# TensorE turns the identity matrix during five long waits, and three helpers name their semaphores in another order

## The chip, the cores and the metric

The kernel runs on all 8 cores of one Trainium2 chip, every core with the same program and the same full problem. The metric is the device time of the slowest core, in microseconds (us). PE is TensorE, DVE is VectorE, ACT is ScalarE, POOL is GpSimd.

## The reference

The reference is two transformer-like blocks over 1024 tokens of 128 features, each of the form x = x + attention(layernorm(x)) + feed-forward(layernorm(x)). Only these parts matter here:

```python
xn = _layernorm(x, axis=-1)
x = x + L0_attn(xn) + L0_ffn(xn)      # 8 causal softmax heads of 64, rms norm, sigmoid gates; r * relu(k)^2 W_v
xn = _layernorm(x, axis=-1)
x = x + L1_attn(xn) + L1_ffn(xn)      # gated delta rule, 4 heads of 32; feed-forward 128-512-128, binarised weights
...
# the recurrence of L1_attn, per token
state = a4 * (state - b4 * erase) + b4 * write
read = jnp.einsum('bhvk,bhk->bhv', state, qt)
```

## The kernel before

The 1024 tokens are 8 tiles of 128. The program is written by hand, one instruction stream for each engine, with semaphores between them. No scheduler moves anything: the order of the work on an engine is the order of the code, with tables of slot numbers (`QUAD`, `FRONT`, `SOLVE_ROWS`) that say at which slot of the attention loop a piece of other work stands.

**Start.** SyncE issues all loads. TensorE turns (transposes) the three 128x128 feed-forward weights (`w3`, L960), then the first four tiles of the normalised tokens (`turn(0)`, L969 and L975), and projects them to queries, keys and values (`project`, L1059, and `values`, L1011). DVE's copy of the turned tokens (`TT`, L1635) stands between `turn(0)` and the first projection.

**Attention.** 32 pairs of heads (8 tiles times 4 pairs). For each pair TensorE makes the scores (L1485, L1488), DVE their maxima (L2092), ACT the exponentials (L927), TensorE turns them (`turn_part`, L1468), DVE and ACT copy the turned weights out (L1970, L918), and TensorE multiplies them with the values (L1501). At the end of a tile, `turn_scales` (L1519) turns the scales `gsb` that DVE made (L2075). `attention_out` (L1535) applies the output weights. The second block's first half of the tokens (`s` = 0 below) is worked on in gaps of this loop.

**Last stage** (`after_attention`). It interleaves the second block's two halves: `f_xn(1)` turns the normalised tokens of the second half (L1094), `f_qkv(1)` projects them (L1106), DVE and POOL do a convolution, `b_w` (L1217) applies the inverted triangular system `Tx` of the first half, `b_state` (L1299) is the chain of 32 block states, one short product and one DVE addition (L1907) each, and `b_ffn_out` (L1174) and `f_hidden` (L1134) are the feed-forward work between its steps. DVE inverts the triangular systems row by row (L1988, L1992); the rows of half 1 stand in DVE's order around the first state additions.

A helper `wait(s, names...)` waits until each named event of half `s` has happened. PSUM has eight banks, `bank(0)` to `bank(7)`; which work owns which bank at which time is written out by hand, and waits such as `Pc_ready` or `x1_done` say that the last reader of a bank is done.

Of the kernel before, what the change touches and what calls it, by code (L numbers as in the profile page):

```python
# [13 lines left out]
P = 128  # L14
# [8 lines left out]
def build(nc, A, out):  # L23
# [3 lines left out]
    TILES = NT  # L27
# [11 lines left out]
    SUB = 32  # L39
# [11 lines left out]
    with ExitStack() as ctx:  # L51
# [903 lines left out]
        def _(pe):  # L955

            pe.wait_ge(S("ident_set"), 1)
            pe.wait_ge(S("w3_loaded"), 48)
            for i in range(3):
# [125 lines left out]
            def f_xn(s):  # L1085
                wait(s, "xn1_ready")
                if s == 0:
                    pe.wait_ge(S("l1_loaded"), 16 * L1_LOADS)
                    pe.wait_ge(S("l1_zero"), 1)
                    pe.wait_ge(S("bin_turned"), 2)  # L1090
                else:
                    wait(s - 1, "Pc_ready")
                for g in range(CH):
                    ins = pe.transpose(bank(6)[:, g * P:(g + 1) * P], xn1[:, g, :], ident[:, :])  # L1094
                ins.then_inc(S("xn1_turned"), 1)
# [145 lines left out]
            def b_w(s, p, halves=(0, 1)):  # L1241
                wait(s, "Rv_ready")
                for x in halves:
                    c = "ab"[x]
# [48 lines left out]
            def b_state(s, n):  # L1293
                if n == 0:
                    wait(s, "Ax_ready", "Ax_lower_ready", "Bc_ready")
                    pe.wait_ge(S("back_zero"), 5)
# [140 lines left out]

            turn(0)
            pe.wait_ge(S("TT_ready"), 1)  # L1440
            pe.wait_ge(S("wqk_loaded"), 32)
# [16 lines left out]
            def turn_part(p, hh, part):  # L1458
                pe.wait_ge(S("exp_done"), 2 * p + hh + 1)
                if hh:  # L1460
# [3 lines left out]
                elif p:  # L1464
                    pe.wait_ge(S("PTb_copied"), parts_before(p - 1) + part + 1)
                first, last = part_of(p, part)
                for j in range(first, last):
# [39 lines left out]
            def turn_scales(tile):  # L1507
                pe.wait_ge(S("gs_ready"), tile + 1)
                before = (("xT_ready", 2), ("V_even", 4), ("fo_ready", 2), ("q_placed", 2 * PAIRS))
                if tile < 4:  # L1510
                    pe.wait_ge(S(before[tile][0]), before[tile][1])
                else:
# [3 lines left out]
                    else:  # L1516
                        pe.wait_ge(S("kk_read"), 1)
                for pair in range(PAIRS):
                    ins = pe.transpose(bank(6)[:, pair * P:(pair + 1) * P],  # L1519
# [719 lines left out]
```

## Time and profile before

| | |
|---|---|
| median of 3 timed runs | 368.25 us (367.45 to 368.62) |
| the profiled execution, its own time | 367.54 us |
| span of its slowest core (core 5) | 365.7 us |
| spans of the 8 cores | 358.5 to 365.7 us |
| mean granted TensorE clock of the cores | 0.873 to 0.891 of full speed |
| PE busy on core 5 | 283.5 us, 78% of the span |
| DVE busy | 234.9 us, 64% |
| ACT busy | 148.8 us, 41% |

### The profile page before, as it was taken

The numbers are of one execution on the slowest core, as the hardware profiler recorded it, in microseconds if no ns is written. First come the engines' busy times: TensorE is split into PE (matmuls) and PEld (weight loads), VectorE is DVE, ScalarE is ACT, GpSimd is POOL, SyncE is SP. The second block draws the span as 40 slices with busy tenths as digits, with TensorE's granted clock in tenths as the row PEclk, the third lists the DMA queues.
The fourth block names the chain that finished last, engine by engine and source line by source line (L and its number), as shares of the span: only waits on it lengthen the run. The fifth ranks groups of instructions, "written<-read, shape, count | busy, mean of one in ns | idle before, by whom it ended". The sixth has DMA issues, their size and how long they took to land.

```text
span 365.7 us, 6780 instructions; the slowest of 8 cores (358.5 to 365.7 us)
## 1 busy us (share of the span) xinstructions
PE 283.5 (78%) x2647; PEld 205.3 (56%) x2647; DVE 234.9 (64%) x502; ACT 148.8 (41%) x332; POOL 83.3 (23%) x81
## 2 busy tenths in 40 slices
PE   0598789796898989878699998528768718996963
PEld 0345465463555765656487776515767516895952
DVE  2435734756454566886866669585999798544563
ACT  1224433434343665467534455409372620702011
POOL 1200300008410001815604005010747940000000
PEclk9999758789699999989989999876969975998695
DMA  5860000000000000000000000000000000000011
GB/s 128 174 66 1 2 1 0 2 0 2 0 0 2 3 1 2 0 2 0 2 0 4 3 2 2 0 2 0 0 1 2 4 0 0 3 2 2 2 31 30
DMA packets 9792, 4.34 MB, mean 12 GB/s; under 512 B 5024, under 2 KB 9504, under 8 KB 9760
## 3 DMA queue, kind: packets, MB, share of 16 engines
q1 hardware_dynamic: 9760, 3.89, 5.4%
q8 instruction: 22, 0.36, 0.4%
q14 instruction: 10, 0.08, 0.1%
HBM read 3.37 MB, written 0.52 MB: 11 GB/s over the span
## 4 chain that ended last, share of the span: by engine, by line
PE 55%; DVE 31%; ACT 7%; issue 5%; DMA 1%; SPq 0%; DVEq 0%; ACTq 0%
PE ps_all L1501 8%; PE ps_all L1468 8%; PE ps_all L1485 7%; PE ps_all L1217 6%; PE ps_all L1059 5%; DVE terms L1988 3%; DVE nb L2092 3%; DVE cy L1772 3%; PE ps_all L1299 2%; PE ps_all L1535 2%; DVE Tt L1992 2%; DVE gsb L2075 2%; PE ps_all L1134 2%; PE ps_all L1519 2%; PE ps_all L1174 2%
## 5 line engine op out<-in xcount | busy, mean ns | idle before, releaser
L2092 DVE TENSOR_REDUCE nb<-ps_all 128x1 f32<-128x128 f32 (+7 forms) x64 | 45.3, 750 | 21.3 <-PE ps_all L1488 21.2
L1501 PE MATMUL ps_all<-PT,V 128*64 128x128 f32 x576 | 43.8, 302 | 8.9 <-ACT PT L918 8.7
L1970 DVE COPY PT<-ps_all 128x384 f32<-128x384 f32 (+3 forms) x48 | 25.2, 553 | 38.6 <-PE ps_all L1468 38.5
L927 ACT ACTIVATE Pbuf<-ps_all,nb 128x128 f32<-128x128 f32 (+7 forms) x64 | 47.0, 745 | 4.6 <-DVE nb L2092 4.6
L1468 PE MATMUL ps_all<-ident,Pbuf 128*128 128x128 f32 x288 | 47.6, 295 | 1.2 <-ACT Pbuf L927 1.2
L1501 PEld LDWEIGHTS ps_all<-PT,V 128*64 128x64 f32 x576 | 35.7, 151 | 16.7 <-issue 15.7
L918 ACT ACTIVATE PT<-ps_all 128x384 f32<-128x384 f32 (+3 forms) x48 | 22.1, 489 | 53.5 <-PE ps_all L1468 53.3
L1485 PE MATMUL ps_all<-K,Qp 64*128 64x512 f32 (+3 forms) x192 | 41.6, 539 | 0.1
L1468 PEld LDWEIGHTS ps_all<-ident,Pbuf 128*128 128x128 f32 x288 | 33.4, 149 | 8.3 <-issue 5.1
L1485 PEld LDWEIGHTS ps_all<-K,Qp 64*128 64x128 f32 x192 | 16.6, 195 | 16.8 <-issue 15.5
L1299 PE MATMUL ps_all<-St,Qp 128*128 128x32 f32 x64 | 14.1, 307 | 12.6 <-ACT Qp L817 10.0
L1299 PEld LDWEIGHTS ps_all<-St,Qp 128*128 128x128 f32 x64 | 12.3, 236 | 16.4 <-ACT Qp L817 10.3
L1907 DVE TENSOR_TENSOR St<-ps_all,Bc 128x32 f32<-128x32 f32 x32 | 6.1, 190 | 16.8 <-PE ps_all L1299 16.4
L1988 DVE TENSOR_TENSOR terms<-Tt,Lt 128x2 f32<-128x2 f32 (+14 forms) x30 | 15.9, 530 | 0.7
L1772 DVE SCALAR_TENSOR_TENSOR cy<-qkv_in,conv_w,cy 128x512 f32<-128x512 f32 x12 | 13.7, 1184 | 4.1 <-ACT qkv_in L739 4.1
L1519 PE MATMUL ps_all<-ident,gsb 128*128 128x128 f32 x32 | 6.4, 334 | 12.3 <-DVE gsb L2075 12.2
L935 ACT ACTIVATE Rn<-ps_all 128x512 f32<-128x512 f32 x8 | 4.8, 599 | 26.2 <-PE ps_all L1519 26.2
L479 POOL TENSOR_TENSOR ce<-cy 128x512 f32<-128x512 f32 x2 | 2.1, 1040 | 57.1 <-ACT cy L649 57.1
L1217 PE MATMUL ps_all<-Rv,Tx 128*128 128x128 f32 (+1 forms) x64 | 9.4, 311 | 5.8 <-DVE Tx L1863 5.8
L927 ACT ACTIVATION_READ_ACCUMULATOR Pbuf<-ps_all,nb 128x1 f32 x64 | 13.5, 212 | 0.0
L1535 PE MATMUL ps_all<-wo_sb,xT_OT 128*128 128x128 f32 x64 | 10.1, 308 | 4.3 <-ACT gam L714 2.8
L1962 DVE COPY K<-ps_all 128x512 f32<-128x512 f32 x8 | 5.5, 692 | 12.2 <-PE ps_all L1059 12.2
(252 smaller groups left out, 551.9 us busy)
## 6 DMA issues: line engine op xcount, KB each, us to landing
X<-in_L_attn_tokens_dram SPq DMA_DIRECT2D x2, 256.0 KB, 3.8
hT<-in_L_ffn_w_dram SPq DMA_DIRECT2D x2, 256.0 KB, 5.6
kqT<-in_L_attn_wv_dram SPq DMA_DIRECT2D x1, 256.0 KB, 4.5
wq_sb<-in_L_attn_wq_dram SPq DMA_DIRECT2D x1, 256.0 KB, 5.2
wk_sb<-in_L_attn_wk_dram SPq DMA_DIRECT2D x1, 256.0 KB, 6.4
wo_sb<-in_L_attn_wo_dram SPq DMA_DIRECT2D x1, 256.0 KB, 6.1
Tt<-unit_dram SPq DMA_DIRECT2D x1, 256.0 KB, 9.0
out_dram<-res SPq DMA_DIRECT2D x1, 256.0 KB, 4.2
```

The costliest lines, as they stand in the source:

```text
L918: act.activation(turned_weights(p, 1)[:, first * P:last * P], turn_bank(part)[:, 0:(last - first) * P], ACT.Copy).then_inc(S("PTb_copied"), 1)
L927: act.activation(weights_of(p, hh)[:, 0:W], heads_banks(p, hh)[:, 0:W], ACT.Exp, bias=nb[:, u:u + 1], accum_out=rs[:, u:u + 1]).then_inc(S ...
L1059: pe.matmul(bank(at + c), weights[:, 2 * pair:2 * pair + 2, :].rearrange("p h e -> p (h e)"), TT[:, half * HALF:(half + 1) * HALF], start= ...
L1217: return pe.matmul(bank(at)[:, c:c + m], lhs[:, i, :], flat[:, i * n:i * n + m], start=True, stop=True)
L1299: pe.matmul(state_bank(s), Ax[:, n % NB, n // NB, :], St[:, state_before(s, n), :], start=True, stop=True).then_inc(S(f"AS{n}_done"), 1)
L1468: ins = pe.transpose(turn_bank(part)[:, (j - first) * P:(j - first + 1) * P], weights_of(p, hh)[:, j * P:(j + 1) * P], ident[:, :])
L1485: pe.matmul(heads_banks(p, hh)[:, c * 512:c * 512 + w], Qp[r, tile, pair, :], K[r, pair, c * 512:c * 512 + w], start=True, stop=c < tile // 4)
L1501: ins = pe.matmul(bank(5)[64 * hh:64 * hh + 64, pair * P:(pair + 1) * P], V[:, j, (2 * pair + hh) * E:(2 * pair + hh + 1) * E], turned_wei ...
L1772: v.scalar_tensor_tensor(row, qkv_in[:, i, k:k + CH * P], conv_w[:, i, k:k + 1], row, ALU.mult, ALU.add).then_inc(S(f"conv{i}_{k}"), 1)
L1970: v.tensor_copy(turned_weights(p, 0)[:, first * P:last * P], turn_bank(part)[:, 0:(last - first) * P]).then_inc(S("PTa_copied"), 1)
L1988: v.tensor_tensor(part, Tt[:, 0:i, :, 0:i].rearrange("p c b j -> p b c j"), Lt[:, 0:i, :, i].rearrange("p j b -> p b j").unsqueeze(2).to_b ...
L2092: v.tensor_reduce(nb[:, u:u + 1], heads_banks(p, hh)[:, 0:W], AX.X, ALU.max, negate=True).then_inc(S("max_ready"), 1)
```

## The change

A new function `keep_busy` turns the identity matrix into a given piece of PSUM, some number of times. Nobody reads the result. It is called in these places:

- the first loads: 8 turns before the wait for the feed-forward weights, 20 before `turn(0)`, 4 between `turn(0)` and the first projection
- the last tile's scales: 30 turns before the wait for `gs_ready` of tile 7
- three waits of the last stage: 60 turns before `xn1_ready` in `f_xn(1)`, 60 before the wait for `Tx` in `b_w(0, 0, (0,))`, 60 before the wait for `Ax` in `b_state(0, 0)`

Besides, `turn_part`, `turn_scales` and `f_xn` now name the semaphore that was first last.

```diff
+            def keep_busy(at, turns):
+                for _ in range(turns):
+                    pe.transpose(at, ident[:, :], ident[:, :])
+
             pe.wait_ge(S("ident_set"), 1)
+            keep_busy(bank(1)[:, 0:P], 8)
             pe.wait_ge(S("w3_loaded"), 48)
...
             def f_xn(s):
-                wait(s, "xn1_ready")
                 if s == 0:
...
                 else:
                     wait(s - 1, "Pc_ready")
+                    pe.wait_ge(S("x1_done"), TILES)
+                    keep_busy(bank(6)[:, 0:P], 60)
+                wait(s, "xn1_ready")
...
             def b_w(s, p, halves=(0, 1)):
                 wait(s, "Rv_ready")
+                if s == 0 and halves[0] == 0:
+                    keep_busy(bank(0)[:, 0:P], 60)
...
             def b_state(s, n):
                 if n == 0:
+                    keep_busy(state_bank(s)[:, 0:SUB] if s else bank(4)[:, 0:P], 0 if s else 60)
                     wait(s, "Ax_ready", "Ax_lower_ready", "Bc_ready")
...
+            keep_busy(bank(1)[:, 0:P], 20)
             turn(0)
+            keep_busy(bank(1)[:, 0:P], 4)
             pe.wait_ge(S("TT_ready"), 1)
...
             def turn_part(p, hh, part):
-                pe.wait_ge(S("exp_done"), 2 * p + hh + 1)
                 if hh:
                     pe.wait_ge(S("PTa_copied"), parts_before(p) + part + 1)
...
+                pe.wait_ge(S("exp_done"), 2 * p + hh + 1)
...
             def turn_scales(tile):
-                pe.wait_ge(S("gs_ready"), tile + 1)
...
+                if tile == TILES - 1:
+                    pe.wait_ge(S("x1_done"), tile)
+                    keep_busy(bank(6)[:, 0:P], 30)
+                pe.wait_ge(S("gs_ready"), tile + 1)
```

How the order on TensorE moves, at three places. The waits in brackets are by semaphore name; `ident` alone on the right is a turn of the identity.

At the start, TensorE's first rows before:

```order
L960 MATMUL ps_all<-ident,qk_n 128x128 [waits w3_loaded,ident_set]
L960 MATMUL ps_all<-ident,qk_n 128x128 x2
L969 MATMUL ps_all<-ident,tok 128x128 [waits xn_ready]
L969 MATMUL ps_all<-ident,tok 128x128 x3
L975 MATMUL ps_all<-ident,tok 128x128 [waits tn_ready]
L975 MATMUL ps_all<-ident,tok 128x128 x3
L1059 MATMUL ps_all<-TT,wq_sb 128x512 [waits w3T_ready,wqk_loaded,TT_ready]
```

and of the changed kernel (its line numbers are a few higher):

```order
L959 MATMUL ps_all<-ident 128x128 [waits ident_set]
L959 MATMUL ps_all<-ident 128x128 x7
L966 MATMUL ps_all<-ident,qk_n 128x128 [waits w3_loaded]
L966 MATMUL ps_all<-ident,qk_n 128x128 x2
L959 MATMUL ps_all<-ident 128x128 x20
L975 MATMUL ps_all<-ident,tok 128x128 [waits xn_ready]
L975 MATMUL ps_all<-ident,tok 128x128 x3
L981 MATMUL ps_all<-ident,tok 128x128 [waits tn_ready]
L981 MATMUL ps_all<-ident,tok 128x128 x3
L959 MATMUL ps_all<-ident 128x128 x4
L1065 MATMUL ps_all<-TT,wq_sb 128x512 [waits w3T_ready,wqk_loaded,TT_ready]
```

The 8, 20 and 4 turns stand ahead of the weights' turn, of the tokens' first turn and of the first projection; nothing else has moved.

At the last tile of the attention, TensorE before:

```order
L1468 MATMUL ps_all<-ident,Pbuf 128x128 [waits PTb_copied,exp_done]
L1468 MATMUL ps_all<-ident,Pbuf 128x128 x3
L1519 MATMUL ps_all<-ident,gsb 128x128 [waits Pc_ready,gs_ready]
L1519 MATMUL ps_all<-ident,gsb 128x128 x3
L1468 MATMUL ps_all<-ident,Pbuf 128x128 [waits PTa_copied,exp_done]
L1468 MATMUL ps_all<-ident,Pbuf 128x128 x3
```

and of the changed kernel:

```order
L1481 MATMUL ps_all<-ident,Pbuf 128x128 [waits exp_done,PTb_copied]
L1481 MATMUL ps_all<-ident,Pbuf 128x128 x3
L959 MATMUL ps_all<-ident 128x128 [waits x1_done,Pc_ready]
L959 MATMUL ps_all<-ident 128x128 x29
L1535 MATMUL ps_all<-ident,gsb 128x128 [waits gs_ready]
L1535 MATMUL ps_all<-ident,gsb 128x128 x3
L1481 MATMUL ps_all<-ident,Pbuf 128x128 [waits exp_done,PTa_copied]
L1481 MATMUL ps_all<-ident,Pbuf 128x128 x3
```

The 30 turns stand between the end of the attention's own turns and the wait for the scales, and in `turn_part` the two semaphores have changed places.

Ahead of the chain of states in the last stage, TensorE before:

```order
L1174 MATMUL ps_all<-w2T,hT 128x128 [waits Pc_ready,h_ready]
L1174 MATMUL ps_all<-w2T,hT 128x128 x3
L1299 MATMUL ps_all<-St,Qp 128x32 [waits Bc_ready,back_zero,Ax_lower_ready,Ax_ready]
L1174 MATMUL ps_all<-w2T,hT 128x128 [waits Pc_ready,h_ready]
L1174 MATMUL ps_all<-w2T,hT 128x128 x3
L1299 MATMUL ps_all<-St,Qp 128x32 [waits state]
```

and of the changed kernel:

```order
L1182 MATMUL ps_all<-w2T,hT 128x128 x3
L959 MATMUL ps_all<-ident 128x128 x60
L1310 MATMUL ps_all<-St,Qp 128x32 [waits Bc_ready,back_zero,Ax_lower_ready,Ax_ready]
L1182 MATMUL ps_all<-w2T,hT 128x128 [waits Pc_ready,h_ready]
L1182 MATMUL ps_all<-w2T,hT 128x128 x3
L1310 MATMUL ps_all<-St,Qp 128x32 [waits state]
```

The 60 turns stand ahead of the first state's wait. Behind the first state there is one feed-forward piece (L1182, before L1174) and then the wait for the state that DVE adds.

## Rows read from the trace of the kernel before

**Rows 1.** The page: the chain that ended last, by engine.
```profile
PE 55%; DVE 31%; ACT 7%; issue 5%; DMA 1%; SPq 0%; DVEq 0%; ACTq 0%
```
**Rows 2.** Spans and mean granted clock of two of the eight cores.
```profile
core 3: 358.5 us, clock 0.890
core 5: 365.7 us, clock 0.874
```
**Rows 3.** Timeline, PE, core 5, start: start us, us, line, count, [idle before <-releaser].
```profile
7.51 0.87 PE L960 MATMUL ps_all<-ident,qk_n 128*128 128x128 f32 x3 [7.51 <-DMA qk_n<-in_L_ffn_W_v_dram]
12.45 1.12 PE L969 MATMUL ps_all<-ident,tok 128*128 128x128 f32 x4 [4.07 <-DVE tok L1624]
15.32 2.08 PE L1059 MATMUL ps_all<-TT,wq_sb 128*128 128x512 f32 x2 [0.84 <-DVE TT L1635]
18.89 1.91 PE L1059 MATMUL ps_all<-TT,wq_sb 128*128 128x512 f32 x2
25.04 1.02 PE L1059 MATMUL ps_all<-TT,wq_sb 128*128 128x512 f32 x2
25.90 1.02 PE L1059 MATMUL ps_all<-TT,wk_sb 128*128 128x512 f32 x2
29.51 0.49 PE L1485 MATMUL ps_all<-K,Qp 64*128 64x128 f32 x4
```
**Rows 4.** Timeline, PE, core 3, the same stretch.
```profile
11.07 1.11 PE L969 MATMUL ps_all<-ident,tok 128*128 128x128 f32 x4 [2.75 <-DVE tok L1624]
13.94 2.08 PE L1059 MATMUL ps_all<-TT,wq_sb 128*128 128x512 f32 x2 [0.84 <-DVE TT L1635]
26.94 0.49 PE L1485 MATMUL ps_all<-K,Qp 64*128 64x128 f32 x4
```
**Rows 5.** SyncE's timeline, and the page's DMA issues (KB, us to landing).
```profile
6.24 2.39 SPq L422 DMA_DIRECT2D wk_sb<-in_L_attn_wk_dram  x1
...
wk_sb<-in_L_attn_wk_dram SPq DMA_DIRECT2D x1, 256.0 KB, 6.4
```
**Rows 6.** Busy by stretch (PE, PEld, DVE, ACT, POOL, granted clock), and PE timeline, core 5.
```profile
38.00:41.40 3.40, 3.21 (x14) 2.05 (x15) 1.20 (x6) 0.76 (x2) 0.00 (x0) 0.50 0.02 5
41.40:44.80 3.40, 1.86 (x14) 0.90 (x13) 3.14 (x6) 1.56 (x7) 1.35 (x2) 1.00 0.00 0
...
38.19 1.11 PE L969 MATMUL ps_all<-ident,tok 128*128 128x128 f32 x4 [0.44 <-DVE tok L1624]
```
**Rows 7.** One line: ns of one, min/median/max; and timeline, PE, around the last tile.
```profile
L1468 PE MATMUL ps_all<-ident,Pbuf x288: 272/273/476, 31.8 to 232.9; 128*128 128x128 f32 x144
...
223.19 1.04 PE L1468 MATMUL ps_all<-ident,Pbuf 128*128 128x128 f32 x8
224.63 1.97 PE L1501 MATMUL ps_all<-PT,V 128*64 128x128 f32 x32 [0.40 <-ACT PT L918]
231.45 0.66 PE L1519 MATMUL ps_all<-ident,gsb 128*128 128x128 f32 x4 [3.82 <-DVE gsb L2075]
233.38 3.19 PE L1501 MATMUL ps_all<-PT,V 128*64 128x128 f32 x32
```
**Rows 8.** Timeline, PE, core 5, the three waits of the last stage.
```profile
248.22 1.11 PE L1094 MATMUL ps_all<-ident,xn 128*128 128x128 f32 x4 [7.93 <-DVE xn L1744]
268.48 3.65 PE L1217 MATMUL ps_all<-Rv,Tx 128*128 128x128 f32 x16 [5.84 <-DVE Tx L1863]
301.22 0.64 PE L1299 MATMUL ps_all<-St,Qp 128*128 128x32 f32 x2 [7.96 <-ACT Qp L817]
```
**Rows 9.** Timeline, ACT and DVE, core 5, last stage.
```profile
249.37 0.60 ACT L714 ACTIVATE x1T_last<-ps_all 128x512 f32<-128x512 f32 x1 [0.36 <-PE ps_all L1094]
...
273.01 1.44 DVE L1790 COPY tok<-ps_all 128x512 f32<-128x512 f32 x2 [0.42 <-PE ps_all L1166]
...
305.00 0.19 DVE L1907 TENSOR_TENSOR St<-ps_all,Bc 128x32 f32<-128x32 f32 x1
```
**Rows 10.** Busy by stretch, core 5 (columns as in the sixth group).
```profile
297.40:311.00 13.60, 8.26 (x28) 6.42 (x29) 12.28 (x26) 2.55 (x4) 1.07 (x1) 0.50 0.00 0
```

## The prediction, made before the changed kernel ran

> **What bounds the kernel now.** I read the chain that ended last first: TensorE holds 55% of it, DVE 31% [rows 1]. So TensorE's speed matters, but not everywhere. Then the cores: they run the same program and end 7.2 us apart, and the one with the higher mean clock ends first [rows 2]. The clock is therefore worth microseconds here. Then the timeline of TensorE. At the start the clock record says nothing yet, so I read distances. From 15.32 to 18.89 two projections started, 1.79 us each; from 25.04 to 25.90 one, 0.86 us [rows 3]. The first are at 1.2 GHz, the last at 2.4 GHz. TensorE had done little before them: 7.5 us of nothing, 0.87 us of work, 4.07 us of nothing [rows 3]. The same shows around the last tile: 32 products (L1501) take 1.97 us, and 3.19 us after an idle time of 3.82 us [rows 7]. And the last stage has three idle times of 7.93, 5.84 and 7.96 us [rows 8]; the stretch behind the third is low for 13.6 us [rows 10].
>
> **Does a turn keep the clock up?** The change rests on it. On core 5 the stretch 38.0 to 41.4 is at 0.50 with PE busy 3.21 us, and the next is at 1.00 [rows 6]. Most of that work was turns: the row at 38.19 is four of them in 1.11 us, and four more follow it [rows 6]. So turns bring the clock up as other work does, and I count them fully. The Trainium skill ("TensorE: Matmul & The Clock Gate", Part 4, PE-mode transpose) says the opposite: work in transpose mode does not count as busy in the same way and does not bring the full clock. By that rule the turns would cost and give nothing; it is rival 2. This trace speaks against the page.
>
> **The price of a turn.** One alone takes 0.273 us, eight in a row 1.04 us [rows 7], so each further one (1.04 - 0.27) / 7 = 0.11 us at the high clock, and twice that, 0.22, at the low one. 60 turns are 6.6 us, 30 are 3.3 us.
>
> **The change, place by place, on core 5.**
>
> *Start.* The 8 turns fall in the 7.5 us before the weights (8 x 0.22 = 1.8 us). The weights' turn starts at 7.51 and takes some 0.65 until the next can start; 20 turns at the low clock are 4.4 us, so they end by 12.6, and the tokens come at 12.45 [rows 3]. TensorE then has worked without a break from 7.5 on. With the old work the clock was up some 5 us after the projections began; with this it should be up before they begin. The 4 turns (0.9 us at worst) lie in the 0.84 us idle beside DVE's copy. From 15.32 to 25.04 stand eight products, the first four projections and the four values; at 0.86 each they are 6.9 us, and they took 9.7 [rows 3]: 2.8 us are lost to the low clock. Core 5 needs 14.2 us from the first projection to the first scores, core 3 13.0 [rows 3, 4], so core 3 loses 1.6, and without the loss both need 11.4. So the projections save 2.8 us on core 5, the second turn of the tokens ahead of them 0.4: **3.2 us**. Core 3 saves 1.6 + 0.4 = 2.0. Nothing else steps in: the last weights needed were issued at 6.24 and landed 6.4 us later, at 12.6 [rows 5], before the first projection, and DVE and ACT each drain every second product. On a core where the tokens come early (core 3: 11.07 [rows 4]) and the clock rises late, the 20 turns end up to 1.3 us after the tokens and take back up to 1.3; the bounds of this term on a slow core are 2.0 and 3.3.
>
> *Last tile's scales.* TensorE is free at 227.6 (the start of a row less the idle time before it, here and below) and waits until 231.45. 30 turns end at 230.9, so they hide. Then L1501 runs at 1.97 instead of 3.19, and the turns ahead of it are quicker, of which DVE's and ACT's copies hide most; the gain is between 1.2 (L1501 alone) and 1.7 (half of 3.4 us). DVE waits for exactly these products, so it is on the path: **1.4 us**.
>
> *f_xn(1).* TensorE is free at 240.3; 60 turns end at 246.9, the tokens come at 248.2. The four turns then take 0.66 instead of 1.11 [rows 7, 8], but ACT had waited for them only 0.36 us [rows 9]. Behind it ACT's own order (copies, a table load) sets the time of the convolution, which is DVE's; the faster projections (L1106) wait for it. **0.4 us**, bounds 0 and 0.5.
>
> *b_w.* Before, TensorE was free at 262.6 and `Tx` came at 268.5. 60 turns from 262.6 would end at 269.2, 0.7 too late. But the products ahead of them run at the high clock now, and end 1 us earlier or more, so the turns end about when `Tx` does. Behind the wait 16 products took 3.65 us at the low clock. DVE waited 0.42 us for the turned tokens behind them [rows 9] and everything behind is DVE's (L1825, L1837). **0.5 us**, bounds -0.7 (the turns come too late) and 1.0.
>
> *b_state.* TensorE is free at 293.3; 60 turns end at 299.9, the state is asked for at 301.22 [rows 8]. Behind the first state stands one feed-forward piece, about 1 us, and then a wait for the second state, which DVE adds at 305.00 behind four rows of its solve [rows 9]. DVE does not wait for TensorE there. From 299.9 to 305.2 TensorE is thus busy for 1 us of 5.3, so I expect the clock to fall again, and the stretch that was low behind it stays low from about 304 on. What was low before that, 297.4 to 304 [rows 10], was not on the path. **0 us**, bounds 0 and 2.5 (the clock stays up and the pieces between the states from 305 to 311, some 5 us, halve).
>
> *The waits' new order.* The semaphore named last becomes the one that is looked at first, by an instruction of its own. Where it is also the one that comes last, the start behind it is later by that one step. L1468 found it so in few places, L1519 at each tile; I price this at 12 times 0.03, **-0.3 us**, bounds -0.8 and 0.
>
> Everything else (DVE, ACT, POOL) has the same instructions in the same order, and bank 0, 1, 4 and 6 are free where the turns write.
>
> **Sum.** 3.2 + 1.4 + 0.4 + 0.5 + 0 - 0.3 = 5.2 us. Against the profiled time, 367.54 - 5.2 = 362.3 us. The median of the runs is 0.7 us above the profiled one, so **363.0 us**.
>
> **What the sum leaves open.** The time is the slowest core's. At the start the cores come closer together, since all are warm early: 26.94 and 29.51 at the first scores [rows 3, 4] become about 25 and 26.5. Between there and the last tile the 7.2 us of spread [rows 2] leave some 4 us that depend on where the clock falls on each core. I do not change this part, but every core enters it at another point, so the slowest may gain or lose 1 to 2 us.
>
> **Rivals.**
>
> 1. *Only the start pays, and not whole.* For: the last stage is DVE's and ACT's at all three places (idle of TensorE, small waits for it), and the slowest core's attention may get a worse pattern of the clock. Against: at the last tile DVE plainly waits for L1501. Gain 1.2 to 4 us, likeliest 3: 365.3.
> 2. *Turns do not hold the clock (slower).* The place is `f_xn(1)` and `b_w`. With a clock that falls at 242.8 the last 37 of 60 turns take 0.22 each and end at 251, 2.7 us after the tokens; at `b_w`, with the clock falling at 266.7, 21 remain and end at 271.4, 2.9 us after `Tx`. The start costs up to 0.3 and gains nothing. Together 5.5: 373.8. It decides from the point where the turns end later than the awaited data, so it would also happen in part if a turn cost above 0.13 us (60 x 0.13 = 7.9). Against: [rows 6].
> 3. *The clock stays up through the states.* Then the 2.5 of `b_state` come on top, and perhaps a better `b_w`: 360.
> 4. *No change to be measured.* The gain of the start is given back in the attention on the slowest core, and rival 1 holds elsewhere: 367.8.
>
> **Chances.** Forecast (gain 4 to 6.7 us) 0.58; rival 1, 0.24; rival 3, 0.07; rival 4, 0.04; rival 2, 0.07. A measurement here can tell about 0.3%, 1.1 us, from no change. Faster is the first three, 0.89; same 0.04; slower 0.07. The range is from a gain of 7.5 to one of 2.0 us: 360.7 to 366.3; what is left out is rival 2, rival 4, a piece of rival 1 and the best of rival 3. The forecast's own range is 361.5 to 364.3.
>
> **What would show each step.** Start: projections 0.86 us apart from the first on, first scores at 25 to 26.5 us on every core. Last tile: L1501 near 1.97 us after the scales, granted clock 1.00 through it. `f_xn(1)`: 60 turns end before the tokens, high clock behind. `b_w`: the last turn against DVE's `Tx` copy, and DVE's wait of 0.42 us gone. `b_state`: high clock until about 303, then low until about 310, state additions by DVE's rows as before. Waits: L1519's wait unchanged within 0.05 us. The prediction is wrong if the turns run at the low clock, if one of the four sets of turns ends late, or if the attention's length on the slowest core moves by more than 2 us.

## The result: 2.2% slower, and the profile after

| | before | changed |
|---|---|---|
| median of the timed runs, us | 367.85 (367.41 to 368.62, 4 runs) | 376.15 (375.42 to 377.86, 4 runs) |
| ratio, 95% interval | | 1.0223 (1.0181 to 1.0266) |
| profiled execution, us | 367.54 | 376.89 |
| spans of the cores, us | 358.5 to 365.7 | 369.5 to 375.1 |

363.0 us was forecast: the kernel is 13 us slower than that and outside the range. The ratios leave out the runs in which one die was over 1% longer than the other or the time was over 1.5% above the kernel's fastest; what the lower clock costs is therefore read from single runs and single cores.

The chain of the changed kernel, by engine, against [rows 1]: TensorE's part of it has grown.

```profile
PE 59%; DVE 27%; ACT 7%; issue 5%; SPq 1%; DMA 1%; DVEq 0%; ACTq 0%
```

Spans and mean granted clock of cores, against [rows 2]: the core that was fastest (core 3) is now 13 us longer.

```profile
core 3: 371.8 us, clock 0.856
core 4: 375.1 us, clock 0.846
core 5: 374.1 us, clock 0.852
```

TensorE's timeline at the start on core 4, now the slowest, against [rows 3, 4] (start us, us, line, count, idle before). The turns are L959, the first projections L1065, the values L1017, the first scores L1498.

```profile
7.20 0.90 PE L966 MATMUL ps_all<-ident,qk_n 128*128 128x128 f32 x3 [3.56 <-DMA qk_n<-in_L_ffn_W_v_dram]
7.89 4.47 PE L959 MATMUL ps_all<-ident 128*128 128x128 f32 x20
14.41 1.12 PE L1065 MATMUL ps_all<-TT,wq_sb 128*128 128x512 f32 x2 [0.41 <-DVE TT L1651]
15.38 1.02 PE L1065 MATMUL ps_all<-TT,wk_sb 128*128 128x512 f32 x2
16.23 1.02 PE L1065 MATMUL ps_all<-TT,wq_sb 128*128 128x512 f32 x2
17.95 4.07 PE L1017 MATMUL ps_all<-kqT,TT 128*128 128x512 f32 x8
21.85 1.23 PE L1065 MATMUL ps_all<-TT,wq_sb 128*128 128x512 f32 x2
22.90 1.23 PE L1065 MATMUL ps_all<-TT,wk_sb 128*128 128x512 f32 x2
27.10 0.56 PE L1498 MATMUL ps_all<-K,Qp 64*128 64x128 f32 x4
```

The projections start 0.85 us apart at once (15.38 to 16.23), so the turns did bring the clock up. But from 21.85 on they stand 1.05 us apart, which is neither 0.86 nor 1.72. The stretches of the same core say what that is (columns as in [rows 6]):

```profile
12.80:19.30 6.50, 6.09 (x22) 3.13 (x22) 2.19 (x4) 2.08 (x4) 2.04 (x2) 1.00 0.53 145
19.30:29.90 10.60, 9.67 (x36) 5.12 (x35) 5.16 (x12) 3.60 (x11) 0.00 (x0) 0.81 0.26 65
140.00:181.30 41.30, 38.23 (x290) 26.64 (x290) 28.39 (x46) 24.88 (x54) 15.29 (x12) 0.81 0.00 1
181.30:187.00 5.70, 3.73 (x21) 1.71 (x19) 5.67 (x6) 1.05 (x2) 2.94 (x2) 0.99 0.00 0
```

**A third level, 0.81 of full speed.** It stands in the record of all eight cores from 19.3 to 19.9 us until 181.2 to 181.9 us, wherever the clock is not at 0.50. The trace of before has 1.00 and 0.50 alone, and what was said ahead of the prediction, that the clock has only these two levels, is wrong beyond that trace. All four timed runs of the changed kernel had such cores (mean clocks 0.84 to 0.87 on six of the eight cores or on all). The Trainium skill ("TensorE: Matmul & The Clock Gate", Part 1) has such a level: a current limiter takes a die to 13/16 of the clock when three of its cores run dense products. The level agrees (13/16 is 0.8125). That it ended at 181 us in the middle of dense work, and that it could take one pair of cores alone (e6 and e1 below), speaks against the rule's other half, by which it takes the whole die and holds while the load lasts.

Where the time of core 5 went, stage by stage (before, then changed): until the first scores 29.5 and 27.7 us; from there to the last tile's scales 201.9 and 212.0; scales to output product 5.97 and 4.74; to `f_xn(1)`'s turn 10.81 and 10.88; to the first state 53.00 and 52.32; the first 16 steps of the states 34.88 and 35.51; the rest 29.57 and 30.97. Over the eight cores the attention is 10.0 us longer on the mean, 15.1 on core 4.

The last stage on core 5, against [rows 7, 8]:

```profile
235.62 3.44 PE L959 MATMUL ps_all<-ident 128*128 128x128 f32 x30
239.65 0.66 PE L1535 MATMUL ps_all<-ident,gsb 128*128 128x128 f32 x4 [0.59 <-DVE gsb L2091]
...
247.10 6.71 PE L959 MATMUL ps_all<-ident 128*128 128x128 f32 x60
255.27 0.66 PE L1102 MATMUL ps_all<-ident,xn 128*128 128x128 f32 x4 [1.46 <-DVE xn L1760]
...
268.40 6.75 PE L959 MATMUL ps_all<-ident 128*128 128x128 f32 x60
275.02 2.00 PE L1225 MATMUL ps_all<-Rv,Tx 128*128 128x128 f32 x16
...
300.27 6.71 PE L959 MATMUL ps_all<-ident 128*128 128x128 f32 x60
307.59 0.41 PE L1310 MATMUL ps_all<-St,Qp 128*128 128x32 f32 x2 [0.61 <-ACT Qp L817]
```

Here the turns do what was forecast: a set of 60 takes 6.7 us and leaves 1.46 and 0.61 us of waiting, and the 16 products that took 3.65 us take 2.00. Yet the states (the chain of 32, L1310) are longer: their clock is now low from 340.5 to 354.2 us, 13.7 us long, where before this low stretch was 10.2 us long:

```profile
340.60:354.00 13.40, 10.66 (x166) 9.76 (x167) 6.35 (x20) 2.28 (x5) 0.00 (x0) 0.50 0.01 2
```

### The profile page after: what moved, and what is told of

Same layout as the page of the kernel before. It is cut to its first block, busy times and chain, and to the rows that moved or that the text cites. A ratio compares the mean times of both kernels' runs of the same rounds, so it can differ in the third digit from the quotient of the medians.

```text
span 375.1 us, 7262 instructions; the slowest of 8 cores (369.5 to 375.1 us)
## 1 busy us (share of the span) xinstructions
PE 320.5 (85%) x2889; PEld 236.5 (63%) x2889; DVE 234.5 (63%) x502; ACT 148.4 (40%) x332; POOL 82.9 (22%) x81
## 4 chain that ended last, share of the span: by engine, by line
PE 59%; DVE 27%; ACT 7%; issue 5%; SPq 1%; DMA 1%; DVEq 0%; ACTq 0%
PE ps_all L1514 10%; PE ps_all L1481 9%; PE ps_all L1498 8%; PE ps_all L1065 4%; PE ps_all L1225 4%; DVE terms L2004 3%; PE ps_all L1551 3%; DVE cy L1788 3%; PE ps_all L1310 3%; PE ps_all L1142 2%; DVE Tt L2008 2%; DVE nb L2108 2%; DVE gsb L2091 2%; ACT PT L918 2%; PE ps_all L1017 2%
## 5 line engine op out<-in xcount | busy, mean ns | idle before, releaser
L1514 PE MATMUL ps_all<-PT,V 128*64 128x128 f32 x576 | 45.3, 309 | 9.3 <-ACT PT L918 9.1
L1481 PE MATMUL ps_all<-ident,Pbuf 128*128 128x128 f32 x288 | 49.7, 306 | 1.7 <-ACT Pbuf L927 1.7
L1498 PE MATMUL ps_all<-K,Qp 64*128 64x512 f32 (+3 forms) x192 | 46.0, 589 | 0.0
L1481 PEld LDWEIGHTS ps_all<-ident,Pbuf 128*128 128x128 f32 x288 | 34.9, 153 | 9.4 <-issue 8.3
L959 PE MATMUL ps_all<-ident 128*128 128x128 f32 x242 | 30.7, 290 | 1.7 <-POOL ident L456 1.7
L959 PEld LDWEIGHTS ps_all<-ident 128*128 128x128 f32 x242 | 29.4, 151 | 2.2 <-POOL ident L456 1.7
L1498 PEld LDWEIGHTS ps_all<-K,Qp 64*128 64x128 f32 x192 | 18.2, 214 | 18.9 <-issue 17.4
L1310 PE MATMUL ps_all<-St,Qp 128*128 128x32 f32 x64 | 14.5, 313 | 6.0 <-DVE St L1923 3.6
L1310 PEld LDWEIGHTS ps_all<-St,Qp 128*128 128x128 f32 x64 | 12.4, 237 | 10.4 <-DVE St L1923 5.7
L1551 PE MATMUL ps_all<-wo_sb,xT_OT 128*128 128x128 f32 x64 | 11.6, 340 | 5.0 <-ACT gam L714 3.5
L1501 PEld LDWEIGHTS ps_all<-causal,identb 128*128 128x128 bf16 x64 | 3.7, 98 | 16.9 <-issue 15.7
L1551 PEld LDWEIGHTS ps_all<-wo_sb,xT_OT 128*128 128x128 f32 x64 | 10.5, 248 | 5.9 <-ACT gam L714 3.7
```

The lines of the kernel that those rows point to most:

```text
L959: pe.transpose(at, ident[:, :], ident[:, :])
L1310: pe.matmul(state_bank(s), Ax[:, n % NB, n // NB, :], St[:, state_before(s, n), :], start=True, stop=True).then_inc(S(f"AS{n}_done"), 1)
L1481: ins = pe.transpose(turn_bank(part)[:, (j - first) * P:(j - first + 1) * P], weights_of(p, hh)[:, j * P:(j + 1) * P], ident[:, :])
L1498: pe.matmul(heads_banks(p, hh)[:, c * 512:c * 512 + w], Qp[r, tile, pair, :], K[r, pair, c * 512:c * 512 + w], start=True, stop=c < tile // 4)
L1514: ins = pe.matmul(bank(5)[64 * hh:64 * hh + 64, pair * P:(pair + 1) * P], V[:, j, (2 * pair + hh) * E:(2 * pair + hh + 1) * E], turned_wei ...
L1551: ins = pe.matmul(out_bank(tile)[:, 0:P], OT[:, pair * P:(pair + 1) * P], wo_sb[:, pair, :], start=(pair == 0), stop=(pair == PAIRS - 1))
```

## The experiments

A run is called capped below where the mean clock of some cores lies 0.03 or more under that of the others or of the kernel's other runs; in the profiles these are the cores at 0.81. The kernel before was capped in 11 of its 124 runs beside the experiments, with 374.6 to 391.9 us. Most capped runs above 380 us, e11's apart, have mean clocks of 0.75 to 0.81 on their slowest cores; no profile shows one of them, so it is not shown that they are the same event. Each group of runs shares a chip.

### Which part of the change

**e1_no_start**, the changed kernel without the turns of the start:

```diff
-            keep_busy(bank(1)[:, 0:P], 8)
...
-            keep_busy(bank(1)[:, 0:P], 20)
...
-            keep_busy(bank(1)[:, 0:P], 4)
```

> The changed kernel without its 32 turns at the start; the 30 and the three times 60 later ones and the new order of the waits stay. Theory A: the turns at the start let every core enter the first projections at the full clock, and this brings the granted clock of all cores down to 0.81 from about 19.5 to 181 us. Then this kernel shows only the levels 1.00 and 0.50, first scores at 27 to 29.6 us, the attention back at 198 to 202 us a core, and 366 to 369 us (the changed kernel's last stage gained 1.9 us up to the first state and lost about 2 behind it). Theory B: the 0.81 belongs to the later turns or to the chip of that day; then the level is still there and the time stays at 374 to 377.

Measured: 369.41 us, ratio 1.0032 (1.0007 to 1.0057). Attention 201.5 us on the mean core, against 200.4 before and 210.4 in the changed kernel. Seven of 12 runs were capped, six with 369.2 to 371.2 us and one with 385.4; the others took 366.4 to 368.0, no less than before. In the profile cores 2 and 3 were at 0.81 from 251 to 357 us, behind the dense products after `f_xn(1)` (core 2: the 60 turns, the products, the fall):

```profile
237.50:244.20 6.70, 6.67 (x61) 6.43 (x59) 5.85 (x16) 0.76 (x3) 0.62 (x1) 1.00 0.00 0
245.60:250.80 5.20, 5.17 (x23) 3.08 (x24) 3.66 (x8) 5.12 (x10) 0.00 (x0) 1.00 0.00 0
250.80:260.00 9.20, 9.15 (x68) 8.84 (x67) 7.00 (x7) 4.52 (x9) 4.90 (x4) 0.82 0.01 2
```

So the large loss hangs on the start, and the turns of the last stage bring the same level there on a pair of cores, for less.

**e2_start_only**, the kernel before with the 8, 20 and 4 turns alone; the same kernel ran again as **e6_start_again** and **e14_start_third** on two other chips.

```diff
+            keep_busy(bank(1)[:, 0:P], 8)
             pe.wait_ge(S("w3_loaded"), 48)
...
+            keep_busy(bank(1)[:, 0:P], 20)
             turn(0)
+            keep_busy(bank(1)[:, 0:P], 4)
```

> The kernel before plus the 8, 20 and 4 turns at the start and nothing else. Theory A: 0.81 from about 19.5 to 181 us on all cores, 375 to 378 us. Theory B: no 0.81, first scores at 25 to 27 us on all cores, 364 to 366 us.

> The kernel before plus the 8, 20 and 4 turns at the start, again, with more runs. Theory A: runs in two groups, near 364 to 366 (no core below a mean clock of 0.86) and near 372 to 378 (one die or both at 0.82 to 0.84), the second in 30 to 100% of the runs, where the kernel before has its slow runs in some 20%. If the four runs of the first time were chance, the share is that of the kernel before.

> The turns of the start alone (8, 20, 4) once more, as the comparison on this chip. Theory T (the less time since the launch when the dense products begin at full clock, the likelier 0.81, whatever the chip): most runs with 0.81 from 19 to 180 us, 372 to 377 us; those without, 364 to 366 us. Theory C (it is the chip that decides, and the hold only seemed to help): few or many, but the same share as the kernels with a hold in this comparison.

Measured: medians 370.23, 375.45 and 376.61 us; capped in 2 of 4, 8 of 8 and 6 of 7 runs. The three runs without it: 364.24, 365.88 and 364.42, which is 1.6 to 3.2 us under the kernel before on the same chip: the forecast's term of the start. Its mechanism shows too: on all eight cores of e2 the first scores come 11.4 us after the first projection, the figure that the prediction gave for a start without loss. In one execution of e6 only cores 6 and 7 were at 0.81. Their attention took 210.0 and 206.2 us, that of the other six 198.0 to 203.9. Core 5 and core 6 are the two ends of that range:

```profile
core 5: 357.0 us, clock 0.890
core 6: 370.6 us, clock 0.828
```

The large loss of the changed kernel is therefore brought by its start, and it is the clock's. The kernel as changed, again on the second of these chips:

**e5_changed_again**, the changed kernel, not edited.

> The changed kernel word for word, on the same chip and in the same job as the next three, to see in how many of its runs the clock comes down. Theory A (as the start-only kernel's four runs refined it: turns at the start make a fall to 0.81 likelier, run by run, not certain): a part of the runs uncapped with 362 to 366 us, the others 370 to 378. Theory A': the fall is certain with the whole change, because the later turns add a second chance for it: nearly all runs over 369.

Measured: 375.49 us; 12 of 14 runs capped, always some of cores 4 to 7 (in one run cores 2 and 3 too), in the profile on all four of them, from 18.7 to 19.0 us until about 179. The two other runs took 367.27 and 367.89: even without 0.81 the whole change gains nothing, though its start alone gains up to 3.

Where that gain goes shows on cores 0 to 3 of e5's profile, which were never at 0.81. Their first scores come at 26.1 to 26.6 us (28.5 on the mean core before), and scales to output product take 4.74 us (5.97). But the first 16 steps of the states take 37.1 to 37.6 us, where e2 takes 34.6 to 34.9. In these steps TensorE stands 0.9 to 1.6 us at one place (L1293) for nothing that the profile shows. All eight cores of the changed kernel have this stop, and so have all eight in the profiles of e12 and e16 below, whose extra turns all stand at the start; e1 and e2 have it on none, before on two of eight. So it moves with what stands ahead on TensorE, not with the turns beside the states; its cause is open.

**e3_order_only**, the kernel before with the new order of the waits and no turn (in `turn_part` and `f_xn` too, cut here; `f_xn(1)` also keeps its new wait for `x1_done`):

```diff
             def turn_scales(tile):
-                pe.wait_ge(S("gs_ready"), tile + 1)
...
+                pe.wait_ge(S("gs_ready"), tile + 1)
```

> The changed kernel without any turn of the identity: only the new order of the waits (and the wait for x1_done in f_xn(1)). If the order is worth what I priced it, 0.3 us more (bounds 0 and 0.8): 368.0 to 368.7. If a semaphore looked at first costs at every turn of the attention, 1 us or more would show, in the scores to scales distance of every core.

Measured: 368.06 us, ratio 1.0022 (1.0006 to 1.0037), so 0.8 us (0.2 to 1.4). One of 12 runs was capped (379.4).

**e4_three**, the kernel before with 30 turns at the scales, 60 at `f_xn(1)`, 60 at `b_w`, and no others; **e8_scales_only**, with the 30 turns alone (the diff shows these; e4's sets of 60 are those of the change):

```diff
+                if tile == TILES - 1:
+                    pe.wait_ge(S("x1_done"), tile)
+                    keep_busy(bank(6)[:, 0:P], 30)
```

> The kernel before plus three of the later sets of turns: 30 before the last tile's scales, 60 in f_xn(1), 60 in b_w. No turns at the start or before the chain of states; the waits in their old order, except those that stand behind the turns. The changed kernel shows 1.2 us gained up to the attention's output, 0.5 from the tokens to b_w, 0.2 behind it. If these hold and what was lost behind the first state (about 2 us) belongs to the 60 turns before it, this kernel has 365.5 to 366.5 us. If the loss comes from more instructions on TensorE anywhere (a stall in fetching them, 1.2 us, stands in the changed kernel's row L1293), or from another pattern of the clock, it stays, and the time is 367 to 368.5.

> The kernel before plus only the 30 turns ahead of the last tile's scales. In the changed kernel this place measured 1.2 us gained (scales to the output product, 5.96 to 4.74 us). Alone it should show the same at its place: 366.3 us, if nothing behind it moves; where the pattern of the clock or of the fetch stalls behind it changes, up to 1.5 us of that is lost again, 366 to 368. Because it stands ahead of no dense products of 512 columns, no core pair should be at 0.81 in the last stage.

Measured: e4 367.54, ratio 1.0012 (0.9984 to 1.0040), 3 of 12 runs capped at 370.4 to 371.6, the other nine with a median of 367.2. In its profile, with no core at 0.81, the way from `f_xn(1)` to the first state takes 53.2 to 53.7 us on seven cores and 52.3 on one, where before takes 53.0 on all. e8 367.62, ratio 0.9993 (0.9979 to 1.0007), none of 12. In e8 the way from scales to output product fell to 4.74 us on all cores, from 5.9 to 6.1, and the gain went: on six of eight cores `f_xn(1)` to the first state takes 53.8 to 54.0 us instead of 53.0, and the first 16 steps of the states are 35.6 on the mean core instead of 35.1. Core 3 has a stretch at 0.50 that core 0, where the same stage took 53.0 us, does not have at the same place behind its `f_xn(1)`:

```profile
core 3: us, PE busy (x) PEld busy (x) DVE busy (x) ACT busy (x) POOL busy (x), PEclk, DMA share, GB/s
...
283.80:287.00 3.20, 3.20 (x107) 1.64 (x109) 0.42 (x1) 1.24 (x1) 3.05 (x3) 0.50 0.02 5
```

```profile
core 0: us, PE busy (x) PEld busy (x) DVE busy (x) ACT busy (x) POOL busy (x), PEclk, DMA share, GB/s
...
278.60:282.00 3.40, 3.12 (x134) 1.99 (x134) 1.39 (x4) 2.21 (x4) 3.26 (x5) 1.00 0.02 5
```

A piece that starts 1.2 us earlier meets the low stretches at other places. The stage lengths show that this gain was given back there; that the extra low stretch is the cause is read from these cores, and no run moves it alone.

### What brings the 0.81: not the loads

In e2 the loads of the second layer still run beside the first projections. **e7_after_loads** keeps TensorE on turns and lets the projections wait for all loads (against e2):

```diff
-            keep_busy(bank(1)[:, 0:P], 4)
+            keep_busy(bank(1)[:, 0:P], 90)
+            pe.wait_ge(S("l1_loaded"), 16 * L1_LOADS)
+            keep_busy(bank(1)[:, 0:P], 4)
```

> As the start-only kernel, but TensorE makes 90 turns instead of 4 behind the tokens' turns and then waits until all loads have landed (26.5 us) before the first projection, so that the dense products at the full clock no longer run beside the loads. Costs some 12 us: 373 to 375 where the clock stays up. Theory L (the loads beside the products bring the clock down): no run with a level of 0.81, all runs 373 to 376. Theory D (dense products at the full clock right behind turns, on all cores, do it, loads or not): 0.81 from about 31 us in as large a share of the runs as in the start-only kernel, those at 382 to 388.

Measured: 379.77, ratio 1.0321 (1.0296 to 1.0345), none of 5 runs capped. That fitted theory L. The time was above the expected one because the turns ended before the loads, and on core 5, and on cores 2, 6 and 7, the clock stood at 0.50 in the first projections (four cores, not the five that e12's expectation names):

```profile
13.89 9.99 PE L959 MATMUL ps_all<-ident 128*128 128x128 f32 x90
27.14 1.12 PE L959 MATMUL ps_all<-ident 128*128 128x128 f32 x4 [3.26 <-DMA conv_w<-in_L_attn_w_v_dram]
28.05 1.91 PE L1065 MATMUL ps_all<-TT,wq_sb 128*128 128x512 f32 x2
```

**e9_late_loads** moves the loads instead (e2, and SyncE waits before it issues them); **e10_late_loads_alone** has the loads moved and no turns; **e11_spread_loads** is e9 with the large loads one at a time, each behind the scores of one more pair.

```diff
+            sp.wait_ge(S("k_placed"), PAIRS)
             sp.dma_start(w12[:, 0, :].rearrange("p (t d) -> p t d", t=FT),
```

> Before with the 8, 20 and 4 turns of the start, and SyncE waits for the fourth pair's K to be placed (about 26 us) before it issues the loads of the second layer (w12 to conv_w, 18 of them, about 2 MB); wo is issued ahead of that wait. So the first projections run at 2.4 GHz from 14.4 us without those loads beside them, and the loads run beside the first scores instead (26 to 45 us). Theory L (loads beside the dense projections bring the clock of 0.81): no core at 0.81 from 19 us, 364 to 366 us, and if loads beside any dense full-clock stretch do it, 0.81 from 28 to 35 us on instead of from 19 us, 371 to 376 us. Theory D (dense full-clock products as early as 14 us on all cores are enough): as with the loads where they were, most runs with 0.81 from 19 to 180 us, 372 to 377 us.

> Before with only the loads of the second layer moved to behind the fourth pair's K, no turns. The projections stay at 1.2 GHz until about 25 us, so K is placed at about 28 us and the loads run beside the scores from 28 to 47 us. Theory L in its narrow form (loads beside the projections) and theory D: 367.5 us within 0.5, no 0.81. Theory L in its wide form (loads beside any dense stretch at full clock): 0.81 from 29 to 35 us on in a good part of the runs, 372 to 378 us.

> As the late loads with the turns of the start, but the large loads of the second layer one at a time, each behind the scores of one more pair (27 to 50 us), so that the 16 DMA engines are never all busy for long beside the scores. Theory L in either form: fewer capped runs than with the late loads in one burst, 364 to 366 us where none. Theory D: capped from 19 us as before, 372 to 377 us.

Measured: e9 372.21, ratio 1.0128 (1.0109 to 1.0146), 5 of 5 capped; e10 367.53, ratio 1.0000 (0.9988 to 1.0012), 0 of 12; e11 382.02, ratio 1.0408 (1.0385 to 1.0432), 8 of 8. In e9's profile cores 2 to 5 were at 0.81. Core 3, with a DMA share of 0.01 before the fall:

```profile
12.00:21.10 9.10, 8.12 (x27) 4.23 (x28) 3.96 (x10) 2.46 (x5) 2.04 (x2) 1.00 0.01 4
21.10:25.00 3.90, 3.90 (x9) 1.58 (x8) 1.38 (x2) 1.13 (x2) 0.00 (x0) 0.81 0.00 0
```

Theory L falls: 0.81 comes without a load beside the products. Without the turns moved loads change nothing. e11 lost more because its last loads came too late, and ACT stood for them in the attention, as on core 6, which was never at 0.81 and took 207.2 us for it (201.0 in e9):

```profile
67.58 0.63 ACT L673 ACTIVATE hT<-hT 128x512 f32<-128x512 f32 x1 [7.63 <-DMA conv_w<-in_L_attn_w_v_dram]
```

### What brings the 0.81: the early dense products, and their load

Why was e7 spared? Its projections started later, spread over 3.5 us from core to core instead of 1.5, and half of the cores began them at 1.2 GHz. **e12_hold_ninety** is e7 without the wait for the loads: late, but together and at full clock on every core (22.6 to 24.0 us in e16's profile). **e13_four_turns** has only the last 4 turns, so the clock rises inside the projections.

```diff
-            keep_busy(bank(1)[:, 0:P], 4)
+            keep_busy(bank(1)[:, 0:P], 90)
```

> The turns of the start, but 90 turns (10 us at full clock) instead of the last 4, and no wait for the loads: the projections start at 24.3 us, on all cores within the 1.5 us in which they started at 14 us, and all at 2.4 GHz. Against the kernel whose projections waited for the loads as well (starts from 25.4 to 28.9 us, five of eight cores at 1.2 GHz for a few us then, none at 0.81 in 5 runs) only the spread is missing. Theory S (the clock of 0.81 comes when many cores enter dense products at full clock at nearly the same time): most runs with 0.81 from 29 to 31 us on, 380 to 386 us. Theory T (what counts is how long after the launch the dense products begin, or how long the turns ran ahead of them): no core at 0.81, 373 to 375 us.

> Before with only the 4 turns between the second tokens' turn and the first projection, so that TensorE works on from 11.3 us without the 0.84 us gap and its clock rises in the middle of the first projections (15 to 18 us, not 17 to 21 us), at another moment on each core. Theory S, and any theory in which the step from light work into dense products at full clock brings 0.81: no core at 0.81, 0.5 to 2 us gained, 365.5 to 367 us. Theory D (dense products at full clock this early are enough): a good part of the runs at 0.81 from about 21 us, 370 to 376 us. Rival: the gap is no reason for the late rise, 367.5 us and no 0.81.

Measured: e12 377.36, ratio 1.0256 (1.0236 to 1.0275), 2 of 7 capped (384.9 and 390.1). e13 367.21 with 4 of 10 capped (376.2 to 382.4); its undisturbed runs have a ratio of 0.9964 (0.9941 to 0.9987), and its clock rose at 15.7 to 18.4 us, not 17.1 to 20.9. Against theory S: starts together did not bring 0.81 back in most runs, and rises at other moments on each core did not keep it away.

To part the hold from the chip, e14 (above), **e15_hold_thirty**, **e16_hold_ninety_again** and **e17_turns_between** ran on one chip. e15 has 34 turns instead of the last 4, e16 has 90; e17 is e2 with

```diff
+                    if half == 0:
+                        keep_busy(bank(at + c)[:, 0:P], 4)
                     pe.matmul(bank(at + c), weights[:, 2 * pair:2 * pair + 2, :].rearrange("p h e -> p (h e)"),
```

> The start with 34 turns instead of the last 4: 3.4 us more of turns at full clock, projections from 17.5 us. Theory T: a share of capped runs between that of the start alone and that of the hold of ninety; 367 to 369 us without 0.81, 375 to 380 us with it. Theory C: the same share as the start alone.

> The start with 90 turns instead of the last 4 (projections from 23.5 us) once more. Theory T: capped in under a third of the runs, 375 to 377 us without 0.81. Theory C: the same share as the start alone on this chip, and 383 to 390 us where capped.

> The start alone, and 4 turns (0.45 us) ahead of each of the eight projection products of the first half, so that TensorE is as busy but does less multiplication of full numbers for each us between 14 and 29 us; 3.6 us longer. Theory P (the load of the products themselves in these 10 us trips it): clearly fewer runs at 0.81 than the start alone, 367 to 369 us. If only the early full clock counts: the same share as the start alone, 376 to 381 us where capped.

| same chip | first projection, us | capped runs | not capped, us | ratio |
|---|---|---|---|---|
| before | 14.7 | 1 of 23 | 367.4 | |
| e14, start alone | 14.3 | 6 of 7 | 364.4 | |
| e15, 34 turns | 17.3 | 5 of 13 | 367.6 | 1.0004 (0.9991 to 1.0017) |
| e16, 90 turns | 23.2 | 0 of 5 | 375.8 | 1.0220 (1.0207 to 1.0234) |
| e17, turns between | 15.2 | 0 of 12 | 368.5 | 1.0021 (1.0004 to 1.0037) |

(First projection: mean over the cores of the profile, of the profile shown above for before.) Theory C (the share belongs to the chip) falls: on one and the same chip the hold of 90 turns has none of 5 against 6 of 7, with e15 between them. And e17, with the projections at full clock from 15 us like e14, had none. Core 3 of e14, then core 3 of e17 (stretches with columns as in [rows 6], and two rows of TensorE's timeline):

```profile
18.00:20.00 2.00, 2.00 (x6) 0.94 (x5) 0.71 (x2) 0.60 (x1) 0.00 (x0) 0.91 0.79 25
20.00:22.00 2.00, 2.00 (x5) 0.80 (x4) 0.67 (x1) 0.60 (x1) 0.00 (x0) 0.81 0.85 153
```

```profile
18.00:20.00 2.00, 2.00 (x12) 1.38 (x11) 0.69 (x1) 0.42 (x1) 0.00 (x0) 1.00 0.52 52
20.00:22.00 2.00, 2.00 (x6) 0.81 (x6) 0.69 (x1) 0.44 (x2) 0.00 (x0) 1.00 0.34 19
...
17.22 1.02 PE L1067 MATMUL ps_all<-TT,wk_sb 128*128 128x512 f32 x2
18.09 0.60 PE L959 MATMUL ps_all<-ident 128*128 128x128 f32 x4
```

TensorE is as busy in both. What differs is that four turns stand between the projections, which spreads the same products over 14.4 us until the first scores, instead of 11.4 on the cores of e14 that were not at 0.81. So what counts is how densely these products follow each other at full clock in the first microseconds. That it is their electrical load stays argued: no run changes their data, and none measures a current. The Trainium skill calls that level current-driven ("TensorE: Matmul & The Clock Gate", Part 1); e17 against e14 fits that and does not prove it.

### The smaller dose

**e18_one_between**: as e17, one turn ahead of each product.

```diff
-                        keep_busy(bank(at + c)[:, 0:P], 4)
+                        keep_busy(bank(at + c)[:, 0:P], 1)
```

> The start of 8, 20 and 4 turns, and one turn (0.11 us) ahead of each of the eight projection products of the first half. Without 0.81: the 364.4 us of the start's undisturbed runs and 8 times 0.11, 365 to 366 us, which beats the kernel before by 0.5%. Theory P in a gradual form (the load of the products sets the odds of 0.81, and one turn lowers it little): 0.81 in a third to two thirds of the runs, median between 366 and 376 us. Theory P with a threshold that one turn already crosses: none at 0.81. If the four turns worked by something else than a lower load: as the start alone, most runs at 0.81, 373 to 377 us.

Measured: 366.18 us against 367.17, ratio 0.9973 (0.9959 to 0.9987), 1 of 12 runs capped (388.0), where the kernel before had 1 of 17 on that chip. Its undisturbed runs beat the kernel before by 0.3%, and the changed kernel by 2.4% (0.9973 / 1.0223 = 0.976, two ratios from two chips). Core 0: first scores at 26.91 us, full clock throughout.

```profile
14.79 1.02 PE L1067 MATMUL ps_all<-TT,wq_sb 128*128 128x512 f32 x2
15.65 0.27 PE L959 MATMUL ps_all<-ident 128*128 128x128 f32 x1
15.76 1.02 PE L1067 MATMUL ps_all<-TT,wk_sb 128*128 128x512 f32 x2
...
26.91 0.49 PE L1495 MATMUL ps_all<-K,Qp 64*128 64x128 f32 x4
```

On this chip the start alone did not run, so e18's share of capped runs is compared across chips only.

## Why the prediction was wrong

- **Start (forecast -3.2, bounds 2.0 to 3.3).** This step failed. Its mechanism held as far as it went: full clock from the first projection, and 1.6 to 3.2 us less in the three runs where nothing else happened (e2, e14). What the prediction said in it, "Nothing else steps in", was wrong. Eight cores that enter dense products at full clock draw a third level of the clock, 0.81 from 19 to 181 us, which costs 10.0 us in the attention on the mean core and 15.1 on core 4. The forecast read the clock as having two levels because the trace of before has two; its four rivals shared that. It left 1 to 2 us open for the attention, and named a move of over 2 us there as a sign of being wrong. Rival 4 had the right place, the attention, but only some 3 us of loss in it. No term or bound held this loss.
- **Last tile's scales (-1.4, bounds 1.2 to 1.7).** Measured 1.2 to 1.4 from scales to output product on every core (1.23 on core 5), and the whole of it given back later in e8 (ratio 0.9993). The prediction counted a local gain as one of the end.
- **`f_xn(1)` (-0.4) and `b_w` (-0.5).** The turns ended 1.46 us before the tokens and just with `Tx`, as worked out. `f_xn(1)` to the first state is 0.7 us shorter on core 5 (53.00 to 52.32), but that does not bear out the forecast's 0.9. It holds on six of eight cores of the changed kernel, behind an attention at 0.81. On cores that were not at 0.81 this way is longer by 0.2 to 0.7 us: on all four such cores of e5, the six of e1, and seven of the eight of e4. There the clock record has one more stretch at 0.50, 3.4 us or longer, between 278 and 292 us. Besides, e1 and e4 were capped in 7 and 3 of 12 runs, nearly all at 3 to 4 us a run; e8, which has the 30 turns alone, in none.
- **`b_state` (0, bounds 0 and a gain of 2.5).** The clock fell again, but at 313 us, 5.6 us behind the first state, and for 3.4 us only. The states took 2.0 us more on core 5 (0.6 and 1.4), 2.3 on the mean core. In the second part the low stretch came later and was 3.5 us longer; in the first TensorE stood 1.18 us for nothing that the profile shows. The 60 turns here are not the cause by themselves: e1 has them too, and on its six cores that were not at 0.81 the states take 64.0 to 65.2 us, as before (63.8 to 65.2). A loss was not in the bounds.
- **The waits' order (+0.3, bounds 0 to 0.8).** Measured +0.8 (0.2 to 1.4).
- **Rival 2** was on the right side with the wrong mechanism: the turns held the clock at every place. (Its own terms, 2.7, 2.9 and up to 0.3 us, make 5.6 to 5.9 us, not 5.5; nothing hangs on that.) Core 4 was at 1.00 from 12.8 us, behind nothing but turns of the identity, of weights and of tokens. The rule of the Trainium skill ("TensorE: Matmul & The Clock Gate", Part 4, PE-mode transpose) that the rival rested on does not hold for these turns.

Shown: that the start brings 0.81, that loads beside it are not needed, that the share of capped runs falls with a hold of 90 turns and with turns between the products. Open: why it is a pair, a die or both, why it then lasts some 160 us, why later dense products are spared, and what makes TensorE stop at L1293; e12's two capped runs say that the hold is no full cure.

## What to carry to other kernels

Work that only keeps TensorE warm pays where the products behind it wait for nothing else, and only if the clock then stays: look for a third level in the record of every core, and count the runs that have it beside the median. Before all cores of a chip enter dense products at full clock, try a variant with a little light work between the first of them (here 0.9 us in all). A gain inside a chain whose clock rises and falls is not a gain at the end until the stages behind it have been measured too.

## Not expected of the hardware

- The level 0.81 is a matter of chance in each run: the same program had it in 6 of 7 runs and not in one; it took both dies, one die or one pair of neighbouring cores (in e6's profile cores 6 and 7; in e14's the pairs 2 and 3, 4 and 5).
- Where it came at the start it stayed for about 160 us, broken only by stretches at 0.50: from its first to its last stretch 161.6 to 162.3 us on the eight cores of the changed kernel, 160.0 and 160.3 in e5, 159.6 in e6, 159.9 and 160.8 in e9, 158.9 to 160.1 in e11, 159.1 in e14, the same within 0.1 us on both cores of a pair. (In e1 it came at 251 us and had lasted 106 us when the last stretch at 0.50 began.) It ends in the middle of dense work (core 4 of the changed kernel: TensorE busy 38.23 of 41.30 us before the end). So a short stretch at the start is paid for through nearly the whole attention.
- Turns of the identity at full clock did not draw it in the profiles taken: 90 of them, 10 us long, left the clock at 1.00 on every core in those of e7, e12 and e16.
